# A transformer's second attention: projections spread over the steps, both scores issued back to back, ACT converting the wide part last

### What does this kernel compute?

```python
xq = (x @ wq).reshape(B, T, 32, 64);  xk, xv = ...(B, T, 8, 64)
xq = xq * cos + _rotate_half(xq) * sin          # rope
xk = xk * cos + _rotate_half(xk) * sin
xk, xv = repeat(xk, 4), repeat(xv, 4)           # 4 query heads share a key head
scores = einsum('bqhd,bkhd->bhqk', xq, xk) * scale      # T = 1024
probs = softmax(where(causal, scores, -inf))
out = einsum('bhqk,bkhd->bqhd', probs, xv).reshape(B, T, 32 * 64)
return out @ wo
```

### Which lines change?

The side jobs are put in other steps and slots. PE issues the wide and the narrow scores of a step together, then the first job, pv, and the other two jobs. ACT takes the first job ahead of the step's exponentials and runs p_high of the wide part after all four exponentials and all jobs. DVE takes job 0 ahead of the normalisation and job 1 behind the narrow maximum. The order of the two PSUM banks follows.

```diff
-        JOBS = {0: ("q1t0", "q1t1", "r0"), 1: ("r1", "r2", "ot2"), 2: ("r3", "r4", "r5"), 3: ("r6", "r7", "ot3"),
-                4: ("wo0", "kt0", "wo1"), 5: ("wo2", "kt1", "wo3"), 6: ("ot0", "q0t0", "q0t1"), 7: ("ot1", "", "")}
+        JOBS = {0: ("q1t0", "q1t1", "r0"), 1: ("r1", "r2", "ot2"), 2: ("r3", "r4", ""), 3: ("ot3", "r5", "r6"),
+                4: ("kt0", "wo0", "r7"), 5: ("", "wo1", "kt1"), 6: ("q0t0", "wo2", "q0t1"), 7: ("ot0", "wo3", "ot1")}
...
         for G in range(STEPS):
+            RING += [(G, job(G, 0))] if job(G, 0) else []
             RING += [(G, "pv")] if G >= PV_LAG else []
-            RING += [(G, job(G, slot)) for slot in range(3) if job(G, slot)]
+            RING += [(G, job(G, slot)) for slot in (1, 2) if job(G, slot)]
...  ACT
             for G in range(STEPS):
                 g, n, p, r = of_step(G)
+                side(G, 0)
                 if G:
                     p_high(G - 1, 1)
                 exp_unit(G, 0)
-                side(G, 0)
                 exp_unit(G, 1)
                 side(G, 1)
+                exp_unit(G, 2)
+                exp_unit(G, 3)
                 side(G, 2)
-                exp_unit(G, 2)
                 p_high(G, 0)
-                exp_unit(G, 3)
...  DVE
             for G in range(STEPS):
-                side(G - 1, 1)
                 side(G - 1, 2)
                 row_max(G, 0)
+                side(G, 0)
                 if G >= PV_LAG:
                     normalise_o(G - PV_LAG, side_bank(G, "pv"))
-                side(G, 0)
                 row_max(G, 1)
+                side(G, 1)
+            side(STEPS - 1, 2)
...  PE
             for G in range(STEPS):
                 scores(G, 0)
+                scores(G, 1)
+                side(G, job(G, 0))
                 if G >= PV_LAG:
                     side(G, "pv")
-                side(G, job(G, 0))
-                scores(G, 1)
                 side(G, job(G, 1))
                 side(G, job(G, 2))
```

### What does the profiler show before the change?

The page is one execution under the profiler, slowest core; times in us unless marked ns, Lnnn a source line. Parts: engine busy times, 40 slices in busy tenths (PEclk is TensorE's granted clock), DMA queues, the critical chain, the costliest instruction groups (busy, mean ns, idle before and its releaser), DMA issues.

```text
span 686.5 us, 16866 instructions
## 1 busy us (share of the span) xinstructions
PE 601.6 (88%) x7134; PEld 498.6 (73%) x7134; DVE 468.4 (68%) x762; ACT 441.5 (64%) x599; POOL 458.1 (67%) x404
## 2 busy tenths in 40 slices
PE   3979978997888998998999899899899978975796
PEld 2767877985667786886887788688688766764375
DVE  5385367477576876887777687688787765636796
ACT  2322411037688778878878877886887889650694
POOL 6033155354987987897897798789789678661221
PEclk9998999999899999999999999999999999978699
DMA  9050002202999999989999998999999999990001
GB/s 304 3 184 1 1 0 45 56 0 50 153 191 190 187 160 189 186 145 191 198 161 179 198 178 156 185 184 151 184 194 153 185 175 180 200 179 8 1 24 39
DMA packets 317195, 91.79 MB, mean 134 GB/s; under 512 B 305984, under 2 KB 316224, under 8 KB 317120
## 3 DMA queue, kind: packets, MB, share of 16 engines
q1 hardware_dynamic: 316032, 89.67, 73.3%
q10 hardware_dynamic: 1088, 1.05, 0.5%
HBM read 13.11 MB, written 1.05 MB: 21 GB/s over the span
## 4 chain that ended last, share of the span: by engine, by line
PE 42%; POOL 22%; DVE 17%; ACT 9%; issue 5%; SPq 4%; DMA 1%; POOLq 0%; DVEq 0%
PE PS L1116 25%; POOL p_lo L486 14%; PE PS L1348 8%; DVE small L971 8%; ACT probs L652 3%; PE PS L1365 3%; POOL roped L475 3%; ACT p_hi L661 3%; SPq L371 2%; SPq L375 2%; POOL roped L472 2%; PE PS L1281 2%; DVE oT_lo L986 2%; PE PS L1369 1%; ACT oT_hi L633 1%
## 5 line engine op out<-in xcount | busy, mean ns | idle before, releaser
L486 POOL TENSOR_TENSOR p_lo<-probs,p_hi 128x1280 f16<-128x1280 f32 (+7 forms) x128 | 303.2, 2390 | 55.1 <-ACT p_hi L661 54.0
L652 ACT ACTIVATE probs<-PS,small 128x640 f32<-128x640 f32 (+7 forms) x256 | 185.9, 744 | 54.3 <-DVE small L971 53.0
L971 DVE TENSOR_REDUCE small<-PS 128x2 f32<-128x1280 f32 (+7 forms) x128 | 173.3, 1354 | 47.8 <-PE PS L1348 46.6
L661 ACT CAST p_hi<-probs 128x1280 f16<-128x1280 f32 (+7 forms) x128 | 147.4, 1152 | 1.6
L1348 PE MATMUL PS<-k_hi,q_hi 64*128 64x512 f32 (+2 forms) x384 | 82.0, 419 | 26.1 <-ACT probs L652 23.0
L1365 PEld LDWEIGHTS PS<-v_hi,pT_hi 128*128 128x128 f16 x1152 | 76.0, 102 | 12.4 <-issue 9.0
L1365 PE MATMUL PS<-v_hi,pT_hi 128*128 128x65 f16 x1152 | 83.8, 199 | 1.1 <-DMA pT_hi<-p_hi 1.1
L1369 PE MATMUL PS<-v_lo,pT_hi 128*128 128x64 f16 x1152 | 83.4, 199 | 0.0
L1348 PE MATMUL PS<-k_lo,q_hi 64*128 64x512 f32 (+2 forms) x384 | 80.4, 409 | 0.0
L1369 PEld LDWEIGHTS PS<-v_lo,pT_hi 128*128 128x128 f16 x1152 | 77.0, 101 | 0.0
L1348 PEld LDWEIGHTS PS<-k_hi,q_hi 64*128 64x128 f32 x384 | 37.5, 187 | 50.7 <-issue 36.2
(11 more groups left out here) (190 smaller groups left out, 1390.7 us busy)
## 6 DMA issues: line engine op xcount, KB each, us to landing
wgu_nat<-L_ffn_w_gate_up SPq DMA_DIRECT2D x2, 1024.0 KB, 10.9
wkq_nat<-L_attn_wq SPq DMA_DIRECT2D x8, 256.0 KB, 3.4
wo_nat<-L_attn_wo SPq DMA_DIRECT2D x8, 256.0 KB, 3.4
x<-L_attn_x SPq DMA_DIRECT2D x4, 256.0 KB, 5.3
wdn_nat<-L_ffn_w_down SPq DMA_DIRECT2D x1, 1024.0 KB, 13.0
wfc_nat<-L_ffn_w_fc SPq DMA_DIRECT2D x1, 1024.0 KB, 5.7
wpj_nat<-L_ffn_w_proj SPq DMA_DIRECT2D x1, 1024.0 KB, 8.0
pT_hi<-p_hi SPq DMA_TRANSPOSE x64, 5.0
```

The lines of the kernel that those rows point to most:

```text
L486: nc.gpsimd.tensor_tensor(p16_lo[G % 2][:, cols], probs[G % 2][:, cols], p16_hi[G % 2][:, cols], ALU.subtract).then_inc(p_lo_done, 1)
L652: nc.scalar.activation(probs[G % 2][:, start:start + w], PS[:, src:src + w], ACT.Exp, bias=nmax[:, 4 * (G % 2) + u:4 * (G % 2) + u + 1]).t ...
L661: nc.scalar.copy(p16_hi[G % 2][:, cols], probs[G % 2][:, cols]).then_inc(p_hi_done, 1)
L971: nc.vector.tensor_reduce(nmax[:, first:first + 2], both_heads(part)[:, :, 0:blocks(G, part) * P], AX.X, ALU.max, negate=True).then_inc(nm ...
```

### How long did it take before?

| what | value |
|---|---|
| time, median of 3 | 689.73 us |
| time of the profiled execution | 688.26 us |
| span of the profile | 686.5 us |
| PE busy in the span | 601.6 us (88%) |
| POOL busy | 458.1 us (67%) |
| DVE busy | 468.4 us (68%) |
| ACT busy | 441.5 us (64%) |

### What was predicted before the run?

PE's work was taken to bound a group at about 52.5 us, the transposes close behind; with the narrow loop, about 55 us per group, 1 us less, over seven or eight groups 7 to 8 us off 689.7: 682 us, range 672 to 695.

### Did it help?

The edit saved 3.4% of the run time.

The kernel takes 666.54 us after the change (median of 4 runs, 665.03 to 667.17) against 690.32 us before on the same chip (689.38 to 691.03). The ratio is 0.9659, 95% interval 0.964 to 0.9678: 23.8 us less, three times what was forecast and outside the forecast range.

The account below looks back on a forecast made before the run.

Parts of the forecast that it names:

- The surplus lies in unevenness: Attention groups: 56.0 us for eight steps with no engine saturated, PE busy 52.51 and POOL 49.34 us; the surplus comes from unevenness.
- PE's own floor: Full attention group: the work of PE allows no less than about 52.5 us.
- the transposes' floor: Attention groups: near-gapless transposes take about 52.1 us, plus weight loads of 0.58 and 0.54 us in a full group.
- The heaviest PE step: Attention group: the step with most PE work was to fall from about 7.6 to 7.3 us.
- A new loop of narrow scores: Steps with 512 and 384 narrow columns: a loop through PE and two exponentials, some 7.3 us, below which they do not fall.
- POOL's cluster of rope additions: Four-step cluster ending where POOL is filled (7.70 and 8.20 us); the heaviest POOL step loses one addition, 0.46 + 0.74 us.
- The rival: ACT's first job delays p_hi, POOL and transposes in five steps of eight; 1 us more per group, about 697 us; slower: 0.25.

### Why was the prediction wrong in size and right in sign?

The main cause of the 23.8 us is that the four output projections of a group, about 1.45 us of PE each, no longer stand two to a step (steps 4 and 5 of eight) while step 7 has one small job. With these projections alone spread, and every engine's order and the rope projections left as they were (two small transposes changed places with them), the kernel took 672.88 us against 690.56 us, which is 17.7 us. The traces show two ways in which that works. In the two heavy steps PE had no gap (7.93 and 8.03 us in one group, where the mean step is 7.0 us); after the full change they take 6.46 and 6.86 us there, and 15.4 us less over six groups, in which 22.5 us were gained. And in the light step 7 PE worked only 3.6 us of 5.8 us; in four of six cases its granted clock fell (mean of 0.85 over the step in one of them), and this step and the next took about 1.5 us more, 6 us in all. With a projection in that step the clock stayed at 1.00. With the projections alone spread, step 5 kept two of them and its 8.0 us; the gain was half in step 4 (8.2 us over six groups) and half in steps 7 and 0 (8.0 us).

The end of the path moved as well. Before, 33 of 48 transposes of low parts began the moment POOL had finished the part, so the queue waited for its suppliers; after the change only 6 of 48 did, and the parts waited for the queue.

- *The surplus lies in unevenness, not in work; PE's own floor is 52.5 us per group and the transposes' floor 52.1 us plus 1.1 us of weight loads.* Right about the limit: the six middle groups take 53.1 us each, and the forecast floor is 53.2 us. That the two agree to 0.1 us is partly luck. With 21.1 us of PE's work taken out of these groups as well they took 52.1 us each, below the sum that was called a floor, with the weight loads in them.
- *The heaviest PE step falls from about 7.6 to 7.3 us.* This term was mis-sized. The two steps with two output projections measured 7.92 and 8.03 us and fell to 6.79 and 6.60 us on the mean of six groups, so each lost 1.1 to 1.4 us and not 0.3 us. The longest step of all was step 2 with 8.24 us; the longest after is step 1 with 7.48 us. The lengths before could be read from the trace.
- *A new loop of narrow scores, first job, P.V, normalisation, maximum and two exponentials takes 7.3 us and keeps the steps from falling to the floor; so 55 us per group.* This is the step that failed. The four steps with 512 and 384 narrow columns (0, 4, 1 and 5) measured 6.12, 6.79, 7.48 and 6.60 us, and the group 53.1 us. Only step 1 reached the 7.3 us. It costs 6.9 us in every kernel with the old orders and 7.5 us in the full change and with the new orders alone, so the new orders do cost something there, 3.5 us over six groups. Over the whole attention PE waited 11.0 us for exponentials, against 23.0 us before. The loop is real when it is lengthened: with ACT's wide conversion and third job put ahead of the last exponential the kernel took 730.29 us and PE waited 73.4 us. As the change orders it, it fits inside the step, with step 1 as a possible exception.
- *POOL's cluster of rope additions is a bottleneck that the change relieves.* Half right. With the additions of three tokens cut short in place the kernel took 8.9 us less, a part of it by a clock that fell less often; step 2 itself fell from 8.24 to 7.73 us, so POOL's load did cost time. But moving the rope work later did not help: the kernel with both kinds of jobs spread took 673.87 us, no better than 672.88 us with the output projections alone, because steps 3 and 4 grew by what step 2 lost.
- *The rival: ACT's first job ahead of the narrow conversion holds POOL back.* It didn't come about; POOL waited 9.3 us for the conversions where it had waited 54.0 us.
- *What the prediction lacked:* the clock, which it read only from a group where it stood at 1.00. Over six groups it was 0.98 before and 1.00 after. It also lacked that the parts don't add up. Spreading the jobs alone gave 16.4 us (673.87 us), the new orders with the old places of the jobs cost about 3 us (693.05 us, ratio 1.0046), and together they gave 23.8 us. Where the remaining 7.3 us come from stays open: the kernel with the jobs alone still has two output projections in step 5 (8.03 us, against 6.60 us after), so they can be the new orders' or those of this last projection.

### What carries over to other kernels?

Where a loop's steps differ in load and buffers reach only two or three steps ahead, cut the trace at a fixed event of each step and compare the lengths: a step in which one engine has no gap and which is longer than the mean is a candidate for its excess, up to the next floor, and a step in which PE is half idle can cost as well, through the clock there and in the step behind it. Two engines can both be without a gap; which of them sets the step shows only when one is given less to do. Take that floor from a stretch of the same kernel that already runs into it, here the end of the attention, and forecast that the time lands there unless a measured wait says otherwise. Move the job that fills the long step first, and to a step that has room; a rope projection that went into a full step gave nothing. Test an order by itself before crediting it: here it cost 3 us with the old jobs, and its worth with the new ones stays open.

### What did the runs show of the hardware?

PE's granted clock fell within a single step with 3.6 us of work in 5.8 us, in some repetitions of the same step and not in others (mean of 0.85 in one, 1.00 in another), and the next step was up to 1.56 us longer (8.14 us against 6.58 us). With a projection moved into that step it stayed at 1.00 in all six repetitions.

The queue of the transposes acts as a floor here: two float16 transposes of 128 x 2304 a step, issued almost back to back, came to 52.1 us per eight steps near the end of the attention before, and in the six groups after the change the DMA engines moved 189 GB/s at a share of 1.14. The Trainium skill, "DMA: Bandwidth & Descriptors", section "Latency and other measured facts", gives 261 GB/s for one non-contiguous kernel and about 350 to 400 GB/s for contiguous transposes; the runs here stay below both, and the measurement decides. A second issuing engine is no plain way past it: the same page of the Trainium skill, section "Silent corruption: two transposing streams in flight at once", says that a later stream must wait until the earlier one has completed. No run here shows that.

The transposes of one size differ among themselves, with the queue full or not: from 2.4 to 3.9 us in both kernels. The longest before, then the longest after:

```profile
189.28 3.87 SPq L371 DMA_TRANSPOSE pT_hi<-p_hi  x1
```

```profile
300.72 3.90 SPq L376 DMA_TRANSPOSE pT_lo<-p_lo  x1
```

In the six groups the 96 transposes add up to 287.9 us before (3.00 us each) and 299.8 us after (3.12 us each), and what lies between them to 53.3 and 18.9 us. So the gaps lost 34.4 us and the stretch 22.5 us; the transposes took back 11.9 us. Why they got longer on the mean isn't shown: before, those behind a gap of over 1 us (3.04 us on the mean of 17) were no shorter than those that followed at once (2.98 us on the mean of 52).
